# Gate and up projections as seven half-depth products for two weight tiles and two token halves, in fp16

### What does this kernel compute?

```python
# x: (2, 4096, 4096), w_gate and w_up: (11008, 4096), w_down: (4096, 11008)
s = silu(einsum('bsh,ih->bsi', x, w_gate))
k = int(0.5 * I)                      # I = 11008
_, idx = top_k(-abs(s), k)            # for each token, the k smallest |s| ...
s = s with those set to 0
s = s * einsum('bsh,ih->bsi', x, w_up)
x = layernorm(x + einsum('bsi,hi->bsh', s, w_down))
...
x = layernorm(x + ffn(x))             # the second MLP, not changed
```

### Which lines change?

The 82 gate tiles after the first four, and all 86 up tiles, are taken in pairs. For a pair, the weights are split in two tiles of rows and two halves of depth (A11, A12, A21, A22), x in two halves of depth and two of tokens. The 2x2 block product is computed by a scheme with seven block products (P1 to P7, each 16 matmuls over a depth of 2,048) in place of eight. Sums of the x blocks are made once, at the start (three further slabs of `X`). For each pair VectorE makes four sums of weight blocks (128x2048, fp16), ScalarE takes three snapshots of PSUM banks to SBUF, further products accumulate into the same banks, and VectorE adds three times a bank and a snapshot; the fourth result stays in a bank. All 16-bit data of the kernel becomes fp16. The up stage stores u itself (`uscr`), not s times u; all masks are made from s and u, with |s| by a bitwise and, so |s| is no longer stored by rows. The threshold counts are run three to a pair, one tile of 128 tokens at a time with two tiles in SBUF (before: four), and split 3,456 to 7,552 between VectorE and ScalarE (before: 4,736 to 6,272). Masking the first 22 tiles runs over the last two pairs and into the down projection, whose first matmuls wait mask by mask. Weight loads are per block, half the size of before and twice as many. The diff, cut to its core:

```diff
-CD = 4736
+CD = 3456
...
+NG = (IT - HP) // 2
+NP = NG + IT // 2
+NST = 2 * (NP - 2 - NG)
+SH = 2048
...
-    sscr = nc.dram_tensor("sscr", [IT, 128, T], BF16, kind="Internal").ap()
-    kscr = nc.dram_tensor("kscr", [IT, 128, T], FP16, kind="Internal").ap()
-    qscr = nc.dram_tensor("qscr", [NU, 128, T], BF16, kind="Internal").ap()
+    sscr = nc.dram_tensor("sscr", [IT, 128, T], FP16, kind="Internal").ap()
+    uscr = nc.dram_tensor("uscr", [NST, 128, T], FP16, kind="Internal").ap()
...
+    prods = []
+    for p in range(NP - 1):
+        prods += [("P1", p), ("P5", p)] + ([("P4", p - 1)] if p else [])
+        prods += [("P6", p), ("P2", p), ("P3", p), ("P7", p)]
+    e = NP - 1
+    prods += [("P1", e), ("P5", e), ("P4", e - 1), ("P6", e), ("P3", e), ("P7", e), ("P2", e), ("P4", e)]
...
+    seq = []
+    for rnd in range(4):
+        teams = [0] * 4 + [1, 0] * (BITS - 4) + [1] * 4
+        k = [0, 0]
+        for a in teams:
+            seq.append((2 * rnd + a, k[a]))
+            k[a] += 1
...
+    def step_slot(q, j):
+        k = 3 * q + j - 2
+        return k if 0 <= k < len(seq) else None
...
+        X, = lay(0, ("X", [128, 7, 16, N], FP16))
+        pa, = lay(114688, ("pa", [128, NA, T], FP16))
+        wslot, = lay(159744, ("wslot", [128, 9, SH], FP16))
...
         def tensor_program(h):
...
-            for it in range(HP, IT):
-                w = p_at[("G", it)]
-                h.wait_ge(d_w[w % 4], w_landed(w))
-                for hf_ in range(2):
-                    u = at[("G", it, hf_)]
-                    free_bank(h, u)
-                    for kc in range(KC):
-                        mm = h.matmul(bank(u)[:], wring[:, w % 4, kc * 128:(kc + 1) * 128],
-                                      xtb[:, kc, hf_ * N:(hf_ + 1) * N],
-                                      start=(kc == 0), stop=(kc == KC - 1))
-                    mm.then_inc(p_unit, 1)
-
+
+            def product(to, slot, slab, start):
+                for k in range(16):
+                    mm = h.matmul(banks[to][:], wslot[:, slot, k * 128:(k + 1) * 128], X[:, slab, k, :],
+                                  start=(start and k == 0), stop=(k == 15),
+                                  skip_group_check=not start)
+                mm.then_inc(p_prod, 1)
...
+            def p1(p):
+                landed(("A11", p))
+                if p < 2:
+                    h.wait_ge(a_silu, 3 * p + 1)
+                elif p - 2 < NG:
+                    h.wait_ge(a_silu, silu_at["C21", p - 2])
+                else:
+                    h.wait_ge(a_c21, p - 2 - NG + 1)
+                product(3 * (p % 2), raw["A11", p], 0, True)
+
+            def p5(p):
+                if p < 2:
+                    h.wait_ge(a_silu, 3 * p + 2)
+                else:
+                    h.wait_ge(v_add, add_at["C12", p - 2])
+                if p == 0:
+                    h.wait_ge(v_t, 16)
+                h.wait_ge(v_sum, sum_at["S1", p])
+                product(3 * (p % 2) + 1, SA, 4, True)
+
+            def p4(p):
+                h.wait_ge(v_add, add_at["C22", p])
+                product(3 * (p % 2), raw["A22", p], 6, False)
+
+            def p6(p):
+                h.wait_ge(v_sum, sum_at["S2", p])
+                h.wait_ge(a_snap, snap_at["s1", p])
+                product(3 * (p % 2), SB, 5, False)
+
+            def p2(p):
+                landed(("A12", p))
+                if p < 2:
+                    h.wait_ge(a_silu, 3 * p + 3)
+                else:
+                    h.wait_ge(v_add, add_at["C11", p - 2])
+                product(3 * (p % 2) + 2, raw["A12", p], 2, True)
+
+            def p3(p):
+                h.wait_ge(v_sum, sum_at["S4", p])
+                h.wait_ge(a_snap, snap_at["s5", p])
+                product(3 * (p % 2) + 1, SA, 3, False)
+
+            def p7(p):
+                h.wait_ge(v_sum, sum_at["S3", p])
+                h.wait_ge(a_snap, snap_at["s16", p])
+                product(3 * (p % 2), raw["A21", p], 1, False)
...
+            def gated(seg, b, k, t):
+                if seg == 0 and b == 0:
+                    if k == 0:
+                        if t == 0:
+                            h.wait_ge(v_add, add_at["C22", NP - 2])
+                            h.wait_ge(a_c21, NP - 1 - NG)
+                        if t == 3:
+                            h.wait_ge(a_c21, NP - NG)
+                        if t == 4:
+                            h.wait_ge(v_add, len(adds))
+                    if t == 0:
+                        h.wait_ge(v_pa, k + 1)
+                return stationary[seg][:, k, t * 128:(t + 1) * 128]
...
         def scalar_program(h):
...
+            def take(i, p):
+                if p:
+                    c = ("C11", "C22", "C12")[i]
+                    if p - 1 < NG:
+                        h.wait_ge(a_silu, silu_at[c, p - 1])
+                    elif 2 * (p - 1 - NG) < NST:
+                        h.wait_ge(d_u[i], 16 * (p - NG))
+                    else:
+                        h.wait_ge(v_add, add_at[c, p - 1])
+                h.wait_ge(p_prod, prod_at[("P1", "P5", "P6")[i], p])
+                h.activation(snap[:, i, :], banks[3 * (p % 2) + (i == 1)][:], AF.Identity).then_inc(a_snap, 1)
+
+            for p in range(NG):
+                if p:
+                    silu_of_add("C22", p - 1, 1, 1, 1)
+                take(0, p)
+                take(1, p)
+                if p:
+                    silu_c21(p - 1)
+                take(2, p)
+                silu_of_add("C11", p, 0, 0, 0)
+                silu_of_add("C12", p, 2, 0, 1)
...
+            def count(q, j):
+                n = step_slot(q, j)
+                if n is None:
+                    return
+                t, k = seq[n]
+                if k == 0:
+                    h.wait_ge(d_tok[t % 2], tok_landed(t))
+                    if n == 0:
+                        h.wait_ge(v_key, len(silus))
+                        h.wait_ge(d_s[0], 16 * 22)
+                        h.wait_ge(d_s[1], 16 * 22)
+                        h.wait_ge(d_s[2], 16 * 21)
+                        h.wait_ge(d_s[3], 16 * 21)
+                else:
+                    h.wait_ge(v_thr, step_at[t, k - 1] + 2)
+                if n:
+                    h.wait_ge(a_cnt, n)
+                h.activation(ja[:], tok[t % 2][:, CD:], AF.Sign, bias=thr[:, t:t + 1], scale=-1.0,
+                             accum_out=cnta[:, t:t + 1]).then_inc(a_cnt, 1)
+
+            for p in range(NG, NP):
+                q = p - NG
+                if p == NG:
+                    silu_of_add("C22", p - 1, 1, 1, 1)
+                take(0, p)
+                count(q, 0)
+                take(1, p)
+                if p == NG:
+                    silu_c21(p - 1)
+                else:
+                    copy_c21(p - 1)
+                count(q, 1)
+                take(2, p)
+                count(q, 2)
+            copy_c21(NP - 1)
...
         def vector_program(h):
...
+            for c in range(8):
+                h.wait_ge(d_x[c], 48)
+                if c < 4:
+                    h.tensor_tensor(slab(4, c), slab(1, c), slab(0, c), op=ALU.subtract).then_inc(v_t, 1)
+                    continue
+                if c == 4:
+                    h.wait_ge(p_slice, 1)
+                    h.wait_ge(v_t, 4)
+                h.tensor_tensor(slab(5, c), slab(3, c), slab(4, c), op=ALU.subtract).then_inc(v_t, 1)
+                h.tensor_tensor(slab(1, c), slab(3, c), slab(1, c), op=ALU.subtract).then_inc(v_t, 1)
+                h.wait_ge(v_t, 4 + 3 * (c - 4) + 1)
+                h.tensor_tensor(slab(6, c), slab(2, c), slab(5, c), op=ALU.subtract).then_inc(v_t, 1)
...
+            def s1(p):
+                landed(("A21", p))
+                landed(("A22", p))
+                if p:
+                    h.wait_ge(p_prod, prod_at["P3", p - 1])
+                h.tensor_tensor(wslot[:, SA, :], wslot[:, raw["A21", p], :], wslot[:, raw["A22", p], :],
+                                op=ALU.add).then_inc(v_sum, 1)
+
+            def s2(p):
+                landed(("A11", p))
+                if p:
+                    h.wait_ge(p_prod, prod_at["P6", p - 1])
+                else:
+                    h.wait_ge(p_std, 2 * HP)
+                h.wait_ge(v_sum, sum_at["S1", p])
+                h.tensor_tensor(wslot[:, SB, :], wslot[:, SA, :], wslot[:, raw["A11", p], :],
+                                op=ALU.subtract).then_inc(v_sum, 1)
+
+            def s3(p):
+                h.tensor_tensor(wslot[:, raw["A21", p], :], wslot[:, raw["A11", p], :], wslot[:, raw["A21", p], :],
+                                op=ALU.subtract).then_inc(v_sum, 1)
+
+            def s4(p):
+                landed(("A12", p))
+                h.wait_ge(p_prod, prod_at["P5", p])
+                h.wait_ge(v_sum, sum_at["S2", p])
+                h.tensor_tensor(wslot[:, SA, :], wslot[:, raw["A12", p], :], wslot[:, SB, :],
```

(189 more changed lines are left out.)

647 lines of the change are left out of this document (333 added, 314 removed).

### Where does the old version spend its time?

The page is one execution under the profiler, slowest core; times in us unless marked ns, Lnnn a source line. Parts: engine busy times, 40 slices in busy tenths (PEclk is TensorE's granted clock), DMA queues, the critical chain, the costliest instruction groups (busy, mean ns, idle before and its releaser), DMA issues.

```text
span 4656.2 us, 55388 instructions; the slowest of 8 cores (4641.6 to 4656.2 us)
## 1 busy us (share of the span) xinstructions
PE 4526.8 (97%) x20846; PEld 2036.0 (44%) x21270; DVE 1741.8 (37%) x2689; ACT 1121.7 (24%) x1080; POOL 213.0 (5%) x396
## 2 busy tenths in 40 slices
PE   7999999999989999999999999999999999999997
PEld 2444444444434444444444444444444444444443
DVE  0111111111179979993122321212666523333113
ACT  1111111111188859880000000000110211111113
POOL 1000000000000000000000000000000000000000
PEclk9999999999989999999999999999999999999998
DMA  9767666667765585555558998878988444445547
GB/s 159 142 129 134 133 132 136 129 136 141 171 151 116 113 206 110 118 112 129 115 108 230 245 226 200 201 170 171 183 186 173 120 84 77 82 77 86 140 78 188
DMA packets 255543, 667.85 MB, mean 143 GB/s; under 512 B 27184, under 2 KB 72240, under 8 KB 222512
## 3 DMA queue, kind: packets, MB, share of 16 engines
q0 software_dynamic: 62448, 352.78, 46.0%
q1 hardware_dynamic: 164032, 238.61, 17.2%
q10 hardware_dynamic: 28800, 72.89, 4.3%
HBM read 865.43 MB, written 151.52 MB: 218 GB/s over the span
## 4 chain that ended last, share of the span: by engine, by line
PE 83%; DVE 9%; DMA 4%; issue 2%; ACT 0%; another core or an unknown queue 0%; DVEq 0%; SPq 0%; POOL 0%; ACTq 0%; POOLq 0%
PE bank L427 30%; PE bank L388 24%; PE bank L410 15%; PE bank L500 6%; DVE jd L722 6%; PE bank L504 6%; DMA xtb<-xT 1%; DMA tok<-ktok 1%; DMA sin<-sscr 1%; PE bank L373 1%; PE bank L486 1%; DMA wring<-w 1%; DVE qo L796 0%; DVE djunk L891 0%; DMA wring<-wd 0%
## 5 line engine op out<-in xcount | busy, mean ns | idle before, releaser
L410 PE MATMUL bank<-xtb,wring 128*128 128x512 bf16 x5394 | 1192.7, 381 | 28.9 <-DVE qo L796 22.8
L388 PE MATMUL bank<-xtb,wring 128*128 128x512 bf16 x5143 | 1127.3, 379 | 5.5
L410 PEld LDWEIGHTS bank<-xtb,wring 128*128 128x128 bf16 x5504 | 540.6, 98 | 681.2 <-issue 38.9
L388 PEld LDWEIGHTS bank<-xtb,wring 128*128 128x128 bf16 x5248 | 513.5, 98 | 619.2
L596 ACT ACTIVATE ja<-tok,thr 128x6272 int8<-128x6272 f16 x120 | 662.7, 5522 | 194.4 <-DMA tok<-ktok 90.9
L722 DVE TENSOR_SCALAR_CACHE_REDUCE jd<-tok,thr 128x4736 uint8<-128x4736 f16 x120 | 616.8, 5140 | 45.9 <-DMA tok<-ktok 45.7
L427 PE MATMUL bank<-wring,pc 128*128 128x512 bf16 x2006 | 442.3, 380 | 7.1 <-DMA wring<-wd 4.9
L705 DVE CAST sst<-gs 128x512 bf16<-128x512 f32 x172 | 74.7, 435 | 983.9 <-ACT gs L567 983.9
L427 PE MATMUL bank<-wring,pb 128*128 128x512 bf16 x2007 | 440.0, 379 | 2.2
L613 ACT ACTIVATE ajunk<-ro 128x512 bf16<-128x512 f32 x64 | 40.3, 630 | 1501.0 <-DVE ro L878 1500.2
L504 PE MATMUL bank<-xf,qring 128*128 128x512 bf16 x1334 | 320.8, 380 | 4.6 <-DVE hb L974 2.4
(11 more groups left out here) (124 smaller groups left out, 1857.2 us busy)
## 6 DMA issues: line engine op xcount, KB each, us to landing
wring<-wu POOLq DMA_DIRECT2D x86, 1024.0 KB, 9.0
wring<-wg POOLq DMA_DIRECT2D x82, 1024.0 KB, 10.4
wring<-wd POOLq DMA_DIRECT2D x80, 1024.0 KB, 11.4
qring<-w POOLq DMA_DIRECT2D x86, 576.0 KB, 5.4
rscr<-ro ACTq DMA_DIRECT2D x192, 256.0 KB, 8.4
rin<-rscr SPq DMA_DIRECT2D x128, 256.0 KB, 8.6
sscr<-sst SPq DMA_DIRECT2D x86, 256.0 KB, 9.9
kscr<-kst SPq DMA_DIRECT2D x86, 256.0 KB, 10.1
```

The costliest lines, as they stand in the source:

```text
L388: mm = h.matmul(bank(u)[:], wring[:, w % 4, kc * 128:(kc + 1) * 128], xtb[:, kc, hf_ * N:(hf_ + 1) * N], start=(kc == 0), stop=(kc == KC - 1))
L410: mm = h.matmul(bank(u)[:], wring[:, w % 4, kc * 128:(kc + 1) * 128], xtb[:, kc, hf_ * N:(hf_ + 1) * N], start=(kc == 0), stop=(kc == KC - 1))
```

### How long did it take before?

| | us |
|---|---|
| median of 3 runs (4652.13 to 4936.44) | 4659.21 |
| span of the profiled execution, slowest core | 4656.2 |
| spans of the eight cores | 4641.6 to 4656.2 |
| TensorE matmuls busy | 4526.8 (97%) |
| VectorE busy | 1741.8 (37%) |
| ScalarE busy | 1121.7 (24%) |

### What was expected?

TensorE was taken to bound the gate and up stages; 4659 less 293 for matmuls, plus 15 for serial counts, 18 for masks and 5 at the start gave 4404 us, predicted as 4405, range 4345 to 4495.

### What happened to the run time?

Faster: a run takes 4.5% less time than it did.

| | before | after |
|---|---|---|
| median of all runs, us | 4657.93 (4652.13 to 4936.44, 4 runs) | 4452.05 (4434.29 to 4572.02, 4 runs) |
| span of the profiled execution, slowest core, us | 4656.2 | 4432.6 |

The ratio of after to before is 0.9548, 95% interval 0.9498 to 0.9598: faster by 4.5%.

What follows compares the result with a forecast made beforehand.

Steps and rivals of the forecast that it cites:

- Seven products take 293 us off the path: Gate and up stages: 16 of every 128 matmuls go in 84 pairs, 1,344 in all, 293 us off the path.
- In the gate stage the added work fits into a pair: Gate stage: weight sums, three adds and the keys make some 12 us of VectorE, within a pair's 24.4 us.
- In the up stage it is tight, but fits: Up stage: ScalarE's work of some 23 us and VectorE's of some 22 us both stay just under a pair's 24.4.
- The strongest way to be slower: Up pairs: two busy engines and TensorE wait for each other, 43 pairs take 32 us each, about 4770 us; slower had chance 0.04.
- Serial counts cost some 15 us: Up stage: 32 of 120 counts lack a partner and wait for their update; pairs overrun by 1 to 3 us, some 15.
- VectorE's stand until the first token tile: Up stage: VectorE stands ahead of the next pair's sum, 15 to 20 us, about what the stage lost before.
- The down projection waits about 18 us for masks: Start of down projection: twelve masks of some 2.8 us each are left, so it waits about 18 us.
- The sum: Whole kernel: 4659 less 293 for matmuls, plus 15 for counts, 18 for masks and 5 at the start, 4404 us.
- the old losses: Up stage before the change: 22.8 us of waits and a clock of 0.96, taken as about equal to VectorE's new stand.
- the start: Kernel start: the sums of x may lose 5 us.

### Why the forecast held, and which of its terms were off

**Main cause of the outcome.** The kernel went from 4658 to 4452 us. The change takes 1,344 of 11,008 gate and up matmuls away, and TensorE bounds these stages: the gate stage fell by 145.0 us for 672 matmuls, 0.2158 us each, the same in fp16 as each took before in bf16. With an eighth product put back in 81 pairs (1,296 matmuls) and all else of the change kept, the kernel took 1.0163 of the time before, where the change stands at 0.9548; on a core at full clock in the gate stage this cost 242.5 us of span, 37 less than 1,296 x 0.2158, since the longer pairs hide waits of the up stage. So the gain is the number of matmuls: all else in the change together (fp16 and other stores among it) saved nothing net. Of the 290 us that the matmuls are worth, 226 arrived; of the rest, 34 us were lost in the up stage and 30 at the start of the down projection.

**Seven products take 293 us off the path.** Right: 1,344 x 0.2158 are 290 us.

**In the gate stage the added work fits into a pair.** Right. Every full pair took 24.2 us, with TensorE busy 987.9 of 987.9 us. VectorE's sums of 2,048 took 1.22 us where 1.38 was the bound used. The Trainium skill ("VectorE: DVE Perf Modes", section "Mode 2×_1P — pack two bf16 into one 32-bit read") has two results a cycle for packed 16-bit operands. The trace agrees: a 16-bit operation on 1,024 elements took 0.69 us, as long as one on 512 float32 elements, and the sums of 2,048 took 1.22.

**In the up stage it is tight, but fits.** Right for 30 of the 43 pairs of the slowest core, at 24.2 us, with ScalarE busy 145 of 160 us. The strongest way to be slower, 32 us for every pair, did not come.

**Serial counts cost some 15 us.** The forecast had each count without a partner wait for the update of the one before, 1 to 3 us a pair. The place was right, the size was not: the three borders between search rounds, where the last four counts of one tile and the first four of the next stand alone, and the pair at the end of the last round lost 39 us. The forecast priced only the update between two counts of one tile. With that dependence removed (all counts against a constant) the borders lost 16 us in place of 30. What was left lies, by the traces, in a term that the forecast did not have: ScalarE's snapshot of a bank waits until u, the last contents of its buffer, is stored, for 21.9 us in all on one core with the constant and 33.8 without. A store of u that is issued while a token load of 2.75 MB is in flight lands just after the load, a median of 13.9 us after its issue where the others take 4.8. With the loads issued from ScalarE's queue 15 stores per core in place of 6 were late like this, and the borders lost 38 us. With an eighth product in each pair, which gives ScalarE and the stores 3.5 us more, they lost 13. No run took the snapshot's wait away or made the load smaller, so its share rests on the traces.

**VectorE's stand until the first token tile, 15 to 20 us, equals what the up stage lost before.** It lost 17.5 us, as forecast. But the two were not equal, and the forecast's own rows say so: next to the 22.8 us of waits they have 330 us at a clock of 0.96, some 13 us more. The kernel before lost 37.0 us in its up stage. That was 19 us in the change's favour, and luck for the sum.

**Missed outright: the last but one up pair, 13.4 us.** The forecast had no term for it. The first masks stand in VectorE's order ahead of the pair's fourth weight sum, and their input was loaded only behind the last stores of u: VectorE stood 17.3 us. With the loads issued earlier and a third buffer the pair lost 1.7 us.

**The down projection waits about 18 us for masks.** The mechanism was right, and 13 masks were left where 12 were forecast; the cost was 30.1 us. TensorE waited 22.0 us, and its clock fell to 0.88 of full over 111 us, which the forecast left out. The pace has two limits that lie close together: VectorE's four operations (2.86 us a mask) and the loads of s. With one operation per mask the first down segment was 9.7 us shorter, with the loads earlier 3.5 us; both at once were not tried.

**The sum.** Forecast 255 us saved, measured 226 in the profiled executions. Against the forecast: matmuls 3, serial counts 24, the unforeseen pair 13, the masks 12; in its favour, the old losses 19, the start 3, the end 2. These make 28 of the 29 us. The time forecast, 4405 us, was 47 under the median of 4452; 29 of them are these terms, and 18 are what the median of the four executions lies above the profiled one of 4434.29 us. That the total came this close is in part luck: terms of 52 us against the forecast met 24 us in its favour.

### What carries over to other kernels?

Where TensorE is busy without a gap, matmuls taken away are worth their full time, and the question is only whether each period still holds the other engines' work; price it by period and not by total, and look for the stretches where a dependent chain or a large transfer joins in. A buffer whose old contents must be stored ties an engine that has slack to one that has none: price the store's landing with whatever large load is in flight then, not at its median (13.9 us against 4.8 here). Work that is put into an engine's order ahead of something TensorE needs, as the first mask here, must have its input loaded well before.

### What did the runs show of the hardware that was not expected?

- A stall costs more than its length: the granted clock of TensorE drops to its lower level, 1.2 of 2.4 GHz, in such stretches. After TensorE had stood still for 12.6 us at the gate's end it was 0.50 from 1126 to 1139 us. Of the first 111 us of the down projection 29 were lost (379 matmuls of 0.2158 us are 82), of which 22 were waits and 7 the clock, at a mean of 0.88. The stretch at the gate's end, in which the granted clock is the third number from the right:

```profile
1126.00:1139.00 13.00, 4.91 (x12) 1.75 (x13) 10.86 (x13) 8.46 (x4) 0.53 (x1) 0.50 0.71 226
```

- There was also a granted clock of 0.81, without any wait of TensorE. In five of the six kernels that were run beside the changed one, both cores of one or two pairs (0 and 1, 2 and 3, 4 and 5) had it until 225 to 259 us, and in the one with both the constant and the loads from ScalarE's queue cores 6 and 7 had it until 1096 us; all other cores ran the gate stage at 1.00, as did all eight of the changed kernel. On core 3 of the run with the eighth product the gate stage took 1151 us against 1125.8 on core 1, with TensorE busy throughout, and weight loads started every 0.263 us in place of 0.216 while it lasted. A hundred microseconds of its stretch, and the rest of the stage (stretch, its length, busy time of PE, PEld, DVE, ACT and POOL, granted clock, DMA share, GB/s):

```profile
147.00:247.00 100.00, 100.00 (x383) 41.41 (x382) 31.74 (x45) 12.84 (x21) 6.35 (x12) 0.81 0.51 100
248.00:1258.00 1010.00, 1010.00 (x4681) 457.82 (x4680) 385.49 (x548) 156.47 (x256) 77.19 (x146) 1.00 0.61 117
```

  What starts and ends it no run here shows.
- A store of 128 KB took 1.7 to 8.1 us to land, median 4.8, and 7.3 to 19.7, median 13.9, when it was issued while a load of 2.75 MB was in flight. Issuing the load from another queue left that as it was (9.0 to 17.9 us, median 12.7).
- ScalarE's snapshots read a PSUM bank between two products that accumulate into it, three times per pair, and in the gate stage this cost TensorE nothing (987.9 of 987.9 us busy).
